# Where VectorE makes the seed of a slot that holds a long sum of the first image

**Profiler page.** How to read it: one execution, slowest core, us unless ns; L and a number is a source line. 1 busy time by engine, 2 the same in 40 slices (tenths; PEclk the granted TensorE clock), 3 DMA queues, 4 the chain that set the end, 5 groups by cost and what they waited for, 6 DMA issues and landing times.

```text
span 2053.2 us, 33489 instructions
## 1 busy us (share of the span) xinstructions
PE 1923.1 (94%) x9947; PEld 1656.1 (81%) x9947; DVE 1708.1 (83%) x3155; ACT 1175.1 (57%) x3523; POOL 987.6 (48%) x1554
## 2 busy tenths in 40 slices
PE   7998987889999999999999999999999999999985
PEld 6787776768888878888888888888888888887864
DVE  5566677797787888888888888988888887898998
ACT  4565554455656555656566666666665666665552
POOL 3343543444455545444545555455545554555442
PEclk9999998899999999999999999999999999999998
DMA  6543332344444444444444444444444454444332
GB/s 190 154 140 101 94 89 65 84 110 126 114 125 109 126 111 112 122 126 114 123 118 125 125 126 127 132 125 123 119 119 126 124 134 117 111 115 112 97 97 67
DMA packets 86436, 239.81 MB, mean 117 GB/s; under 512 B 10410, under 2 KB 43252, under 8 KB 86260
## 3 DMA queue, kind: packets, MB, share of 16 engines
q1 hardware_dynamic: 49396, 186.28, 28.5%
q0 software_dynamic: 36864, 51.40, 15.0%
HBM read 168.70 MB, written 17.56 MB: 91 GB/s over the span
## 4 chain that ended last, share of the span: by engine, by line
PE 71%; DVE 23%; issue 3%; ACT 2%; POOL 1%; DMA 1%; DVEq 0%; ACTq 0%; SPq 0%; POOLq 0%
PE banks L573 67%; DVE hist_all L1072 13%; DVE banks L1072 2%; DVE end_terms L1032 2%; DVE banks L1005 2%; PE banks L679 1%; PE banks L624 1%; DVE mid_terms L1025 1%; DVE mid_terms L1026 1%; DVE factors L1055 1%; PE banks L667 1%; DMA x_in<-in_x 1%; POOL mid_lo L1204 0%; DVE pooled_terms L1059 0%; PE banks L651 0%
## 5 line engine op out<-in xcount | busy, mean ns | idle before, releaser
L1204 POOL TENSOR_TENSOR mid_lo<-mid_terms,mid_hi 128x392 fp32r<-128x392 f32 x512 | 541.3, 1073 | 382.8 <-DVE factors L1055 269.0
L573 PE MATMUL banks<-mid_hi,w_hi 128*128 128x378 f32 (+1 forms) x1536 | 555.6, 362 | 61.3 <-DVE hist_all L1072 47.6
L573 PE MATMUL banks<-end_terms,end_weight 128*128 128x378 f32 (+1 forms) x1536 | 562.2, 503 | 23.6 <-DVE banks L1005 23.6
L573 PE MATMUL banks<-mid_lo,w_hi 128*128 128x378 f32 (+1 forms) x1536 | 523.0, 340 | 0.0
L573 PE MATMUL banks<-mid_hi,w_lo 128*128 128x378 f32 (+1 forms) x1536 | 522.5, 340 | 0.0
L1226 POOL DMA_DIRECT2D end_lo<-end_terms x256 | 227.8, 890 | 588.8 <-ACT end_lo L879 577.7
L1072 DVE SCALAR_TENSOR_TENSOR hist_all<-hist_all,factors 128x784 f32<-128x784 f32 x429 | 459.4, 1071 | 5.6
L573 PEld LDWEIGHTS banks<-end_terms,end_weight 128*128 128x128 f32 x1536 | 291.2, 196 | 169.6 <-issue 39.0
L897 ACT ACTIVATE banks<-banks,conv_bias 128x784 f32<-128x784 f32 x217 | 192.5, 887 | 369.8 <-PE banks L573 369.5
L573 PE MATMUL banks<-end_hi,end_weight 128*128 128x378 f32 (+1 forms) x1536 | 387.7, 388 | 0.0
L573 PEld LDWEIGHTS banks<-mid_hi,w_hi 128*128 128x128 f32 x1536 | 293.9, 191 | 79.9 <-DVE hist_all L1072 61.9
(11 more groups left out here) (97 smaller groups left out, 2040.4 us busy)
## 6 DMA issues: line engine op xcount, KB each, us to landing
end_weight<-end_weights SPq DMA_DIRECT2D x256, 576.0 KB, 3.7
end_lo<-end_terms POOLq DMA_DIRECT2D x256, 196.0 KB, 3.0
x_in<-in_x SPq DMA_DIRECT2D x32, 392.0 KB, 3.6
out<-hist_all SPq DMA_DIRECT2D x32, 392.0 KB, 5.0
hist_all<-in_L_conv_conv_w SPq DMA_DIRECT2D x8, 576.0 KB, 4.6
end_weights<-hist_all SPq DMA_DIRECT2D x8, 576.0 KB, 3.1
hist_all<-in_L_conv_ih_w SPq DMA_DIRECT2D x1, 48.0 KB
hist_all<-in_L_conv_hh_w SPq DMA_DIRECT2D x1, 48.0 KB
```

What stands on the lines that cost most here:

```text
L573: mm = nc.tensor.matmul(bank[:, o0 * HALF:o1 * HALF], w[:, (3 * m if m < 2 else 0) + row, :], (terms if m == 3 else terms[:, m % 2])[:, (o ...
L1204: nc.gpsimd.tensor_tensor(mid_lo[t.n % 2][:, m, :], mid_terms[t.n % 2][:, m, :], mid_hi[t.n % 2][:, m, :].bitcast(f32), ALU.subtract).then ...
```

**Old kernel.**

| what | before |
|---|---|
| median of 3 runs | 2048.18 us (2046.95 to 2051.11) |
| profiled execution | 2054.97 us, span 2053.2 us |
| busy, of the span | PE 94%, VectorE 83%, ScalarE 57%, GpSimd 48% |
| chain that ended last | PE 71%, VectorE 23%, rest 6% |
| seeds in 136 to 350 us | 22, median 0.570 us; TensorE waited for 5 of them, 17.6 us in all |
| TensorE's waits for seeds after 350 us | 2.6 us in all |
| granted TensorE clock, 147 to 180 us / 180 to 195 / 195 to 226 | 1.00 / 0.90 / 0.94 |
| granted TensorE clock, 274 to 289 us / 289 to 322 / 338 to 350 | 0.95 / 0.86 / 0.72 |
| 24 end matmuls (`odd_end`, `even_end`) in the chain of waits | 5.18 us from 110.78; 7.28 us from 194.84; 8.09 us from 288.68 |
| VectorE idle ahead of its seed at 204.71 / 251.78 | 4.66 us / 5.28 us, both for TensorE |
| TensorE idle ahead of the joint gates' first matmuls, 237.75 us | 1.21 us, for `pooled_terms` of VectorE |

**Computes.**

```python
for idx in range(8):
    x = relu(conv3x3(x, conv_w[idx]) + conv_b[idx])
    seq = x.mean((-2, -1))
    ht, ct = dsu(seq, ht, ct)
    if idx != 0:
        hx, cx = ht[0], ct[0]              # the first image's state
        k = k * dsu(k, hx, cx)
        v = v * dsu(v.mean((-2, -1)), hx, cx)[..., None, None]
    q = x.mean((-2, -1))                   # idx 0: k, v begin here
    w = softmax(einsum('bc,btc->bt', q, k) / sqrt(128))
    x = x + einsum('bt,btchw->bchw', w, v) # the sum over idx earlier results
    k, v = append(k, q), append(v, x)
```

**Change tried.** In slots 14, 19, 24, 29 and 34 (the next slot is late, holds layer 3 or higher of the first image, and the slot has an image of its own), VectorE makes the seed of the slot's own image inside that slot's program: behind the long sum of the first image, its middle terms and the end terms, and ahead of the factors and the sum of the image two slots back. In slots 15, 20, 25, 30 and 35 the seed at the head of the program falls away. No other engine's program changes, and no operation is added or removed.

```diff
+            def seeds_before(slot):
+
+                t = AT.get(slot)
+                return t is not None and t.late and t.layer > 2 and AT.get(slot - 1) is not None
+
             def step(slot):
...
-                if prev is not None:
+                if prev is not None and not seeds_before(slot):
                     seed(prev)
...
                 if near is not None and near.direct:
                     form_end(near)
+                if seeds_before(slot + 1):
+                    seed(AT[slot])
                 if attends:
                     make_factors(behind)
                     attend(behind, 0, behind.head)
```

**Forecast.** TensorE was taken to bound the kernel, standing idle for late seeds. Recovered idle time of 12.6 us plus 2 us of clock, less 1 us for stall and delays, gave 13.6 us less: 2034.5 us, range 2029 to 2041.

**After the run.** Run time stayed within half a per cent, down by 0.46%.

The changed kernel took 2041.91 us (median of 7 runs, 2037.7 to 2044.53) against 2050.56 us (7 runs) for the kernel before on the same chips: ratio 0.9954, 95% interval 0.9942 to 0.9965, so 7 to 12 us less. A second series on another chip gave 2040.34 against 2046.04 us, ratio 0.9967 (0.9953 to 0.9982). The kernel is faster by about a third to a half of a per cent. I had forecast 13.6 us less, from the 2048.18 us that three runs of the kernel before had given; the seven runs here put it at 2050.56.

The account below looks back on a forecast made before the run.

Parts of the forecast that it names:

- The main cause of the gain: At five late slots TensorE idles for a seed VectorE makes late; moving it ahead of factors, blends and middle terms recovers idle time.
- Slot 15: VectorE, at the seed's new place in slot 14, stalls about 2.5 us for TensorE's sum bank; no gain counted.
- Slot 20: TensorE's idle time for the seed before the end products: 5.6 of 5.64 us to be won back.
- Slot 25: Idle time of 1.96 us before the end products, less 0.5 us delay of the joint gates' pooled terms: 1.4 us won.
- Slot 30: TensorE's idle time for the seed before the end products: 3.1 us to be won back.
- Slot 35: Idle time before the end products is 6.29 us, but the seed moves only from 340.75 to 338.25: 2.5 us won.
- The clock: End matmuls run slower behind gaps; with those of slots 20 and 30 nearly gone, 2 us, perhaps 4, come back.
- VectorE later waits 4 to 5 us for TensorE in slots 20 and 25, so it can follow: Reason given in the late slots for counting all the recovered TensorE idle time, 12.6 us, as on the path.
- 12.6 us of idle time: Sum of TensorE's recovered waits for seeds at the late slots, all claimed to shorten the kernel.

**Why the prediction had the right side and too large a gain.**

**The main cause of the gain held.** The seed is the VectorE result to which the end products of a slot are added. TensorE no longer stands for seeds that VectorE had put behind factors, blends and the next middle terms: its idle time for seeds fell from 23.6 to 9.2 us over the whole kernel. The seed was moved in slots 14, 19, 24, 29 and 34, and TensorE waits for it at the start of the slot behind each. The kernel took 2041.91 us against 2050.56, ratio 0.9954, and 0.9967 on another chip. With the seeds moved only in slots 19, 24, 29 and 34 it took 2037.69 us, ratio 0.9925.

**The size did not.** The prediction was 13.6 us less, 2034.5 us, with a range up to 2041; measured were 8.65 us less and, on the second chip, 5.7. Of the 7.4 us between 2034.5 and 2041.91, 2.4 lie in the kernel before, which the forecast took as 2048.18 us and which measured 2050.56 here; 5.0 are missing gain.

The steps follow one by one. The changed kernel was traced twice. What a slot won or lost is the start of the seeds behind it in a trace of the changed kernel, less their start in the trace of the kernel before.

- *Slot 15: VectorE stalls 2.5 us for the sum bank; charged 1 us with all other delays.* The stall was 2.61 us, as read. Mis-sized was what it costs: 2.4 us in both traces of the changed kernel. Everything VectorE did next came about 3 us later than before and so met GpSimd's subtractions of slot 15, during which VectorE had stood idle for 1.46 us in the kernel before. The subtraction that forms the rest of the rounded weights took 2.34 us instead of 0.28. ScalarE, which runs in program order, waited 2.54 us for the weight terms behind it, ahead of the relu and the first product's copy; TensorE stood 2.10 us for that copy instead of 0.65, and its granted clock fell behind that (0.83 over 150 to 160 us). With GpSimd's two subtractions in each of these five slots cut from 392 to 16 columns (the short subtractions) the VectorE operation took 0.31 us, the wait was 0.65, and the loss was gone. With the seed moved in slot 14 alone the same 2.10 us of wait were followed by no fall of the clock, 1.4 us of the loss were left by slot 18 and 0.3 by slot 40, and the kernel was not measurably slower (ratio 1.0002). So in that kernel most of the loss was taken up by later slots.
- *Slot 20: 5.6 us of idle time, and with slot 30 together 2 us of clock.* This is the largest miss. The idle time of 5.64 us went, and TensorE ended the first product of slot 20 at 196.8 us instead of 202.1, which is 7.7 us sooner when the 2.4 us lost before are left out: up to here the forecast held, clock included. Then TensorE stood 2.92 us before the second product, 2.3 more than the 0.65 of before. ScalarE's copy came late because VectorE's weight terms did: VectorE ended them at 197.5 us, counted in the same way 1.0 us later than before, since the moved seed and a wait of 0.60 us for its sum bank now stand ahead of them. ScalarE rounded the weights, then came exponentials, and only then the relu of slot 19, at 198.31 us, 3 us after TensorE had finished it. 7.6 - 2.3 = 5.3 us is what the slots won where the clock did not fall again (5.5 us in the second trace, 5.3 with slot 14 left alone); where it fell, in the first trace, they won 2.7. With short subtractions they won 7.3.

  One operation ahead of those weight terms was long in both kernels. In the changed one it was a middle term, 2.46 us instead of 0.56, ended 0.4 us behind GpSimd's two subtractions. In the kernel before it was the weights' rest, 2.38 us instead of 0.28:

```profile
190.44 2.30 POOL L1204 TENSOR_TENSOR mid_lo<-mid_terms,mid_hi 128x392 fp32r<-128x392 f32 x2
...
190.52 2.38 DVE L997 TENSOR_TENSOR hist_all<-hist_all 128x128 fp32r<-128x128 f32 x1
```

  There it stood ahead of the seed and was 2.0 of the 5.64 us: with short subtractions and unmoved seeds the wait was 3.62 us. So in slot 20 the move did not make the delay, as it did in slot 15. It took the seed out of the delay's way and left the copy in it.
- *Slot 25: 1.4 us,* after the joint gates' wait of 0.5 us more. Won were 1.7 and 1.1 us. This held, pooled terms included: TensorE's wait for them grew from 1.21 to 1.68 us.
- *Slot 30: 3.1 us, and a share of the clock's 2.* Won were 2.7 us in both traces of the changed kernel and in that with slot 14 left alone, whether the end products ran slow or not: the wait before the first product was 1.49 us where they ran slow and 3.06 and 3.13 where they ran fast. That product needs terms which VectorE's maximum, ScalarE's exponentials and rounding, and GpSimd's subtraction make one behind the other, and none of them had moved:

```profile
287.57 0.26 ACT L842 ACTIVATE weights<-banks,neg_max 128x4 f32<-128x4 f32 x1 [3.94 <-DVE neg_max L1047]
...
288.76 1.47 POOL L1211 TENSOR_TENSOR mid_lo<-mid_terms,mid_hi 128x392 fp32r<-128x392 f32 x1 [3.82 <-ACT mid_hi L772]
```

- *Slot 35: 2.5 us.* The wait shrank by 2.49 us as read, but 1.1 us stayed won. In the first trace 1.07 us came back before the first product; in the second trace the end products ran slower (their first six took 4.17 us against 3.17) and no wait was left there, with the same 1.1 us won.
- *The clock: 24 end matmuls take 7.28 and 8.09 us behind gaps and 5.18 without one.* The 24 are the 15 matmul records of the two end products and the nine of the first product that follows them in a late slot; it was wrong to call all of them end matmuls. The comparison holds, since all three times are of the same 24. In slot 20 of the changed kernel they took 5.3 us, so 2.0 came back there; in slot 30 what the clock gave went into the wait for the terms.
- *"VectorE later waits 4 to 5 us for TensorE in slots 20 and 25, so it can follow."* This is the step that failed: all 12.6 us of idle time were put on the path. VectorE's idle time is there, but it lies ahead of its next seed. The middle terms, maxima and weight terms ahead of that are what ScalarE and GpSimd wait for, and they did not come sooner when TensorE did: of the 5.6 us in slot 20, 2.3 came back before the second product; of 3.1 and 2.5 us in slots 30 and 35, 2.7 and 1.1 stayed won.

**GpSimd's share.** The change and GpSimd's work together made the shortfall. With short subtractions the move is worth 13 to 22 us by the ratios and 11.6 by the traces; with full ones 4 to 12 us by the two intervals (8.65 and 5.7 by the medians), and 9.2 and 8.0 by the traces. The short subtractions without the move are worth nothing that can be measured (ratio 0.9992). Part of their gain is not the shorter VectorE operation: 0.7 us in slot 30 came from the terms themselves being ready sooner. The Trainium skill (SBUF — State Buffer, SBUF: two separate sides) says that VectorE with two SBUF inputs and a GpSimd operation that reads SBUF share a port pair under an exclusive lock, and that the later one waits until the other is done. The trace agrees: VectorE's addition of two SBUF inputs began 0.3 us behind GpSimd's two subtractions (192.88 us, 2.32 long), took 2.46 us and ended 0.4 us behind them, so it was held over both and not over the first alone. The lock itself is not seen in a record.

**Another order on ScalarE is no cure.** With the relu and the copy put first, the copy's waits fell to 0.65 us and the kernel was no faster than the changed one (ratio 0.997): in slot 15 TensorE then stood 1.92 and 1.10 us for VectorE's results. VectorE had in turn waited 1.35 us for exponentials that this order delays, so the run does not show whether ScalarE's order or VectorE's lateness binds.

**What stays open.** In the first pair of traces the span fell by 15.3 us, 6.65 more than the medians did. Of the 15.3, 3.3 came in slot 33 and 6.1 behind slot 40, where nothing was moved; 3.4 of these came near 786 us, where the granted clock was 0.78 and 0.88 in two windows of 10 us of the kernel before and 1.00 in the changed one. In the second trace the stretch behind slot 40 lost 2.0 us. How the clock's falls add up over many executions was not measured, so the split of the 5.7 to 8.65 us into waits and clock is known for single traces only.

**What to carry to other kernels.**

Before you count an idle time as a gain, follow the engines that it frees to their next wait for one another: read which row is released next to last, and what that engine's program holds ahead of it; a gain ends where the second chain ends. An early step that must wait for its input (2.61 us here) delays all that stands behind it on its engine, so try the move without the one slot whose input isn't ready: without slot 14 it had a ratio of 0.9925 (0.9908 to 0.9941) against 0.9954 (0.9942 to 0.9965). Where two engines hinder each other, a shift of one against the other changes the length of its operations, not only their start, or which operation is the long one; compare the longest with the usual time of one form.

**What the hardware showed that I had not expected.**

- The length of a VectorE operation depended on what GpSimd did: a TENSOR_TENSOR of 128 columns took 0.28 us or 2.34 us, one of 392 columns 0.56 us or 2.46 us, and with GpSimd's subtractions cut from 392 to 16 columns they took 0.31 and 0.56. The profile shows this as busy time and not as a wait.
- The same program with the same wait of TensorE (2.92 and 2.93 us) was followed by a granted clock of 0.66 over 10 us in one execution and 1.00 in another; in slot 33, behind 1.26 us, by 0.76 or 1.00 over 14 us. The clock has two levels, full (2.4 GHz, 1.00) and half (1.2 GHz, 0.50 from 341 to 345 us of the kernel before), and one fall behind a short wait cost about 3 us: 3.3 in slot 33. The Trainium skill (TensorE: Matmul & The Clock Gate, What's actually happening) says that how many matmuls run slow at a kernel's start varies from run to run of one kernel. The two traces show such a variation in the middle of a kernel as well.
